# Complex-state attention: another order of VectorE's step, bf16 value parts, and table sums at other steps

### What is the reference?

```python
kv = jnp.einsum('blhi,blhj->blhij', k, v)
mag = jnp.abs(phazor)
ph = (phazor / mag * jnp.exp(-mag)).astype(jnp.complex64)
t = jnp.arange(length, dtype=jnp.float32)[:, None, None, None]
prog = jnp.power(ph[None], t)
filt = prog * phazor_init[None]
n = 2 * length
filt_fft = jnp.fft.fft(filt, n=n, axis=0)
kv_fft = jnp.fft.fft(kv.astype(jnp.complex64), n=n, axis=1)
conv = jnp.fft.ifft(filt_fft[None] * kv_fft, axis=1)[:, :length]
last = jnp.broadcast_to(last_conv_init[None], (batch, H, DQKV, DQKV))
conv_with_past = conv + last[:, None] * prog[None] * ph[None, None]
out_h = jnp.einsum('blhi,blhij->blhj', q, conv_with_past.real)
```

### What was edited?

VectorE's step becomes scan(n), with_q(n - 1), turn(n), carry(n), make_u, where it was scan(n), turn(n), with_q(n - 1), make_u, carry(n). In heads 2 to 7 the values are no longer an f32 operand of the fill: TensorE and ScalarE first split the head's 32 value rows into three bf16 parts, one below the other (96 rows), by spreading the rows into a PSUM bank, copying them to bf16, and taking the copied part off again; the fill then multiplies a bf16 pick of 96 rows by the three parts. The split of head h is made in steps 5 to 7 of head h - 3 (that of head 2 in steps 0 to 2), with three copies on ScalarE for each head. GpSimd's table sums stand at other steps, and the near terms of the first four heads are summed in head 5 where they were in head 3.

```diff
--- before.py
+++ after.py
@@ -40,6 +40,8 @@
 STRIDE = 2
 BLOCKS = SPAN // STRIDE
 HEAD_GROUP = DIM // WIDTH
+SPREAD = 3
+PARTS = SPREAD * WIDTH
 PHZ_LOADS, NEAR_LOADS = 11, 11
 
 
@@ -441,15 +443,15 @@
                                 ).then_inc(self.ready, 1)
 
 
-def lay_on_lanes(copy, laid, own):
+def lay_on_lanes(copy, laid, own, rows=DIM):
 
     half = DIM // 2
     copy(laid[:, 0:TILES // 2, :].rearrange("p t (a c) -> p (t a) c", c=WIDTH),
-         own[:, 0:WIDTH // 2].unsqueeze(2).broadcast_to([DIM, WIDTH // 2, WIDTH]))
+         own[:, 0:WIDTH // 2].unsqueeze(2).broadcast_to([rows, WIDTH // 2, WIDTH]))
     crossed = own[:, WIDTH // 2:WIDTH].rearrange("p (t x a) -> p t x a", x=2, a=PER_TILE // 2)
     for x in range(2):
         ins = copy(laid[:, TILES // 2:TILES, (1 - x) * half:(2 - x) * half].rearrange("p t (a c) -> p t a c", c=WIDTH),
-                   crossed[:, :, x, :].unsqueeze(3).broadcast_to([DIM, TILES // 2, PER_TILE // 2, WIDTH]))
+                   crossed[:, :, x, :].unsqueeze(3).broadcast_to([rows, TILES // 2, PER_TILE // 2, WIDTH]))
     return ins
 
 
@@ -466,6 +468,16 @@
     COLUMNS = 4
     by_column = [column * (TILES // COLUMNS) + within for within in range(TILES // COLUMNS) for column in range(COLUMNS)]
     steps = HEADS * SPANS
+    NEAR_HEADS = (5, HEADS - 1)
+    SPLIT_AHEAD, SPLIT_FROM = SPREAD, 5
+
+    def split_bank(h):
+
+        return ACC_BANK if h == 2 else KQ_BANK
+
+    def taken_of(h):
+
+        return SPREAD * (h - 1)
 
     def v_bank(n):
 
@@ -493,6 +505,7 @@
 
     with ExitStack() as ctx:
         s = Stage(nc, ctx, "phz", g.chapter)
+        triple_rows = s.sb("triple_rows", [DIM, PARTS])
         k_rep = [s.sb(f"k_rep{p}", [DIM, FRAMES]) for p in range(2)]
         q_rep = [s.sb(f"q_rep{p}", [DIM, SPANNED]) for p in range(2)]
         u = [s.sb(f"u{p}", [DIM, TILES, SPANNED]) for p in range(2)]
@@ -506,18 +519,20 @@
         near_c = s.sb("near_c", [DIM, STRIDE, LANE_TILES, PER_TILE])
         near_re, near_im = (s.sb(n, [DIM, LANE_TILES]) for n in ("near_re", "near_im"))
         v_rows = [s.sb(f"v_rows{group}", [DIM, FRAMES]) for group in range(2)]
+        v_parts = [s.sb(f"v_parts{p}", [PARTS, FRAMES], BF16) for p in range(SPREAD)]
         near_same = s.sb("near_same", [DIM, 2, FRAMES])
         near_last = s.sb("near_last", [DIM, 2, ODD])
         (pads_set, k_filled, k_read, q_filled, q_read, rows_filled, rows_read, late_rows_read, picks_laid, v_filled, u_done, drive_done, decay_ready,
          scanned, carry_step, turned, z_ready, q_done, summed, out_copied, projected, table_step,
          levels_ready, odd_made, odd_ready, drives_made, added, paired, near_step,
-         same_done, same_summed, same_out, last_summed, last_out, drives_ready, crossed_even, crossed_odd) = (s.sem(n) for n in (
+         same_done, same_summed, same_out, last_summed, last_out, drives_ready, crossed_even, crossed_odd,
+         v_left, v_taken) = (s.sem(n) for n in (
              "pads_set", "k_filled", "k_read", "q_filled", "q_read", "rows_filled", "rows_read", "late_rows_read", "picks_laid",
              "v_filled", "u_done", "drive_done",
              "decay_ready", "scanned", "carry_step", "turned", "z_ready", "q_done", "summed", "out_copied", "projected",
              "table_step", "levels_ready", "odd_made", "odd_ready", "drives_made", "added", "paired",
              "near_step", "same_done", "same_summed", "same_out", "last_summed", "last_out",
-             "drives_ready", "crossed_even", "crossed_odd"))
+             "drives_ready", "crossed_even", "crossed_odd", "v_left", "v_taken"))
         crossed = (crossed_even, crossed_odd)
         rows_ready = (rows_read, late_rows_read)
         block = g.chapter.block
@@ -548,8 +563,8 @@
                     wait_from(pe, k_read, h)
                 else:
                     pe.wait_ge(q_read, h - 1)
-                    pe.wait_ge(rows_ready[0 if h < HEAD_GROUP else 1], 1)
-                    wait_from(pe, last_out, (h - 2) // HEAD_GROUP)
+                    pe.wait_ge(rows_ready[0], 1)
+                    wait_from(pe, v_taken, taken_of(h) if h > SPLIT_AHEAD - 1 else 0)
                 nc.tensor.matmul(g.ps[:, KQ_BANK if h >= 2 else ACC_BANK, 0:FRAMES], g.wk[:, h, :], g.normed[:, 0:FRAMES],
                                  start=True, stop=True).then_inc(k_filled, 1)
 
@@ -557,8 +572,9 @@
                 pe.wait_ge(k_read, min(h + 2, HEADS))
                 wait_from(pe, q_read, h)
                 if h:
-                    pe.wait_ge(rows_ready[0 if h < HEAD_GROUP - 1 else 1], 1)
-                wait_from(pe, last_out, (h - 1) // HEAD_GROUP)
+                    pe.wait_ge(rows_ready[0], 1)
+                if h == HEADS - 1:
+                    pe.wait_ge(last_out, 1)
                 nc.tensor.matmul(g.ps[:, KQ_BANK if h else ACC_BANK, 0:FRAMES], g.wq[:, h, :], g.normed[:, 0:FRAMES],
                                  start=True, stop=True).then_inc(q_filled, 1)
 
@@ -566,14 +582,35 @@
                 h, t = divmod(n, TILES)
                 group, k = divmod(h, HEAD_GROUP)
                 if t == 0:
-                    pe.wait_ge(rows_ready[group], 1)
-                    if h == 2:
+                    if h < 2:
+                        pe.wait_ge(rows_ready[group], 1)
+                    else:
                         pe.wait_ge(picks_laid, 1)
-                rows = slice(k * WIDTH, (k + 1) * WIDTH) if h > 1 else slice(0, DIM)
-                pick = (g.lane_pick if h > 1 else g.head_pick[k])[rows, t, :]
+                        pe.wait_ge(v_taken, taken_of(h))
+                pick, rows = (g.head_pick[k], v_rows[group]) if h < 2 else (g.lane_pick, v_parts[h % SPREAD])
                 wait_from(pe, u_done, n - 1 if n < TILES else n)
-                nc.tensor.matmul(g.ps[:, v_bank(n), 0:FRAMES], pick, v_rows[group][rows, :],
+                nc.tensor.matmul(g.ps[:, v_bank(n), 0:FRAMES], pick[:, t, :], rows[:, :],
                                  start=True, stop=True).then_inc(v_filled, 1)
+
+            def spread_rows(h):
+
+                group, k = divmod(h, HEAD_GROUP)
+                own = slice(k * WIDTH, (k + 1) * WIDTH)
+                pe.wait_ge(rows_ready[group], 1)
+                if h == 2:
+                    pe.wait_ge(k_read, 2)
+                    pe.wait_ge(q_read, 1)
+                else:
+                    pe.wait_ge(q_read, h - 1)
+                nc.tensor.matmul(g.ps[0:PARTS, split_bank(h), 0:FRAMES], triple_rows[own, :], v_rows[group][own, :],
+                                 start=True, stop=True).then_inc(v_left, 1)
+
+            def take_off(h, part):
+
+                pe.wait_ge(picks_laid, 1)
+                pe.wait_ge(v_taken, taken_of(h) - SPREAD + part)
+                nc.tensor.matmul(g.ps[0:PARTS, split_bank(h), 0:FRAMES], g.minus[:, :], v_parts[h % SPREAD][:, :],
+                                 start=False, stop=True, skip_group_check=True).then_inc(v_left, 1)
 
             def add_blocks(n):
 
@@ -624,7 +661,8 @@
             def sum_same(group):
 
                 pe.wait_ge(same_done, HEAD_GROUP * (group + 1))
-                pe.wait_ge(q_read, min((group + 1) * HEAD_GROUP + 1, HEADS))
+                pe.wait_ge(q_read, NEAR_HEADS[group] + 2 if group == 0 else HEADS)
+                pe.wait_ge(v_taken, taken_of(HEADS - 1))
                 sum_near(group, 0, same_k, FRAMES, same_summed)
 
             def sum_last(group):
@@ -675,13 +713,19 @@
                     fill_k(h + 2)
                 if c == 3 and h + 1 < HEADS:
                     fill_q(h + 1)
-                if c == 5 and h == 1:
+                if c == 4 and h == 1:
                     fill_rows(1)
-                if h % HEAD_GROUP == HEAD_GROUP - 1:
+                split, step_of = (2, c) if n < SPREAD else (h + SPLIT_AHEAD, c - SPLIT_FROM)
+                if split < HEADS and 0 <= step_of < SPREAD:
+                    if step_of == 0:
+                        spread_rows(split)
+                    else:
+                        take_off(split, step_of)
+                if h in NEAR_HEADS:
                     if c == 5:
-                        sum_same(h // HEAD_GROUP)
+                        sum_same(NEAR_HEADS.index(h))
                     if c == 7:
-                        sum_last(h // HEAD_GROUP)
+                        sum_last(NEAR_HEADS.index(h))
                 if c in (2, 4) and h:
                     begin = (c - 2) // 2 * COLUMNS
                     sum_rows(h - 1, by_column[begin:begin + COLUMNS])
@@ -734,6 +778,14 @@
                 nc.scalar.activation(v_rows[1][:, :], g.ps[:, KQ_BANK, 0:FRAMES], ACT.Identity, bias=g.v_rows_bias[:, 1:2]
                                      ).then_inc(late_rows_read, 1)
 
+            def take_part(h, part):
+
+                act.wait_ge(v_left, taken_of(h) - SPREAD + part + 1)
+                if part == 0:
+                    wait_from(act, v_filled, (h - SPREAD + 1) * TILES)
```

(54 more changed lines are left out.)

### What did one profiled run look like?

One profiled execution on the slowest core, in us unless ns is written; L12 is line 12 of the kernel. 1 busy time (PEld: TensorE's weight loads), 2 busy tenths in 40 slices (PEclk: granted clock), 3 DMA queues, 4 the chain that ended last, 5 costly groups with the idle time before them and its releaser, 6 DMA issues. The chain is left out here.

```text
span 637.1 us, 11196 instructions; the slowest of 8 cores (629.0 to 637.1 us)
## 1 busy us (share of the span) xinstructions
PE 533.4 (84%) x4121; PEld 311.8 (49%) x4121; DVE 464.3 (73%) x889; ACT 305.6 (48%) x712; POOL 261.9 (41%) x291
## 2 busy tenths in 40 slices
PE   6869989899899779994688889999888477879993
PEld 4634445444454446562334336788633211257882
DVE  7567999999999984746999994578562899723211
ACT  4461865644650005337556550533225599965540
POOL 5897899988875721005666650111210000000000
PEclk9798999999999999887588888899969755598997
DMA  6003100010010004900000000000070000000000
GB/s 150 13 1 93 56 14 14 3 25 3 1 25 2 2 2 131 290 2 1 0 1 1 0 2 0 1 2 2 1 231 36 0 1 1 1 0 1 1 1 12
DMA packets 10872, 17.86 MB, mean 28 GB/s; under 512 B 4321, under 2 KB 9410, under 8 KB 10050
## 3 DMA queue, kind: packets, MB, share of 16 engines
q1 hardware_dynamic: 10818, 17.15, 9.1%
HBM read 15.45 MB, written 0.19 MB: 25 GB/s over the span
## 5 line engine op out<-in xcount | busy, mean ns | idle before, releaser
L800 POOL TENSOR_TENSOR phz_driven<-phz_u,phz_drive 128x736 f32<-128x736 f32 x64 | 103.3, 1617 | 22.9 <-PE ps L587 20.3
L603 PE MATMUL ps<-phz_back,ident 64*64 64x184 f32 x1024 | 54.4, 326 | 15.6 <-DVE phz_z L959 15.2
L920 DVE TENSOR_TENSOR_SCAN ps<-phz_decays,ps 128x400 f32<-128x400 f32 x64 | 63.7, 995 | 2.8 <-DVE ps L943 0.2
L587 PE MATMUL ps<-phz_driven,ident 64*64 64x184 f32 x1024 | 57.3, 337 | 8.5 <-POOL phz_driven L800 6.3
L1360 POOL TENSOR_TENSOR ssm_h<-ssm_u,ssm_b_lane 128x734 f32<-128x734 f32 x31 | 50.6, 1633 | 26.3 <-ACT ssm_b_lane L1336 26.3
L934 DVE TENSOR_TENSOR phz_back<-ps,phz_turn 128x736 f32<-128x736 f32 x64 | 59.1, 924 | 2.2
L2025 PE MATMUL ps<-wave_wav,wave_pick 128*32 128x367 f32 x256 | 40.5, 778 | 20.5 <-ACT wave_wav L2051 20.5
L196 ACT ACTIVATE phz_prod<-phz_turn,phz_starts 128x46 f32<-128x46 f32 x224 | 51.9, 331 | 9.2 <-POOL phz_turn L133 9.2
L587 PEld LDWEIGHTS ps<-phz_driven,ident 64*64 64x64 f32 x1024 | 33.8, 132 | 43.7 <-issue 22.3
L1281 PE MATMUL ps<-ssm_hc,ident 128*128 128x367 f32 x128 | 55.1, 564 | 0.0
L1438 DVE TENSOR_TENSOR_SCAN ssm_h<-ps,ssm_h 128x734 f32<-128x734 f32 x32 | 53.5, 1676 | 0.9 <-POOL ssm_h L1360 0.8
(11 more groups left out here) (443 smaller groups left out, 983.9 us busy)
## 6 DMA issues: line engine op xcount, KB each, us to landing
moe_w<-in_moe_w SPq DMA_DIRECT2D x4, 2048.0 KB
moe_w<-in_moe_w SPq DMA_DIRECT2D x2, 1024.0 KB, 6.8
phz_drive<-phz_drive SPq DMA_DIRECT2D x16, 92.0 KB, 2.2
phz_wk<-in_wk_w SPq DMA_DIRECT2D x1, 512.0 KB
phz_wq<-in_wq_w SPq DMA_DIRECT2D x1, 512.0 KB
moe_gamma<-in_moe_gamma SPq DMA_DIRECT2D x1, 512.0 KB
moe_b<-in_moe_b SPq DMA_DIRECT2D x1, 512.0 KB
tok_w<-in_tok_kernel SPq DMA_DIRECT2D x1, 256.0 KB, 3.7
```

The source lines that it names most:

```text
L587: ins = nc.tensor.matmul(rows_of_blocks()[to * HALF:(to + 1) * HALF, x, :, :, TERMS:].rearrange("p a k c -> p k a c"), g.ident[rows, rows] ...
L603: ins = nc.tensor.matmul(out[to * HALF:(to + 1) * HALF, :].rearrange("p (a c) -> p a c", c=SPAN), g.ident[rows, rows], back[n % 2][rows, x ...
L800: nc.gpsimd.tensor_tensor(driven[n % 2][:, :, :, :], u[h % 2][:, :, c * SPAN:(c + 1) * SPAN].unsqueeze(1).broadcast_to(shape), g.drive_tab ...
L920: nc.vector.tensor_tensor_scan(g.ps[:, STATE_BANK, 0:2 * SCANNED], decays[n // SPANS % 2][:, :, :, :].rearrange("p t k c -> p (t k c)"), b ...
```

### How long did it take before?

| | before |
|---|---|
| time, median of 2 runs | 639.32 us |
| profiled execution, own time | 638.92 us |
| its span on the slowest core (core 3) | 637.1 us |
| TensorE matmul busy | 533.4 us (84%) |
| VectorE busy | 464.3 us (73%) |
| ScalarE busy | 305.6 us (48%) |
| GpSimd busy | 261.9 us (41%) |
| mean granted TensorE clock, core 3 | 0.873 |

### Faster or slower?

The edit cost 3.1% of the run time.

The changed kernel takes 659.45 us (median) where the kernel before takes 639.23 us; the ratio is 1.0306, with a 95% interval of 1.0276 to 1.0337. With the runs of a second, slower state left out, as in the ratio, the medians are 658.35 and 638.73 us, 19.6 us apart. The forecast was 632 us, with 640 as its upper end.

A forecast was written before the change was run, and what follows sets the result against it. VectorE was taken to set the pace in heads 2 to 7, TensorE nearly full, GpSimd the limit behind. Gains of 2 and 8 us less charges of 2 and 1 gave 7 us, so 632 us, range 624 to 640.

The forecast's parts named there:

- room behind them: GpSimd after the first heads, busy 64.46 of 80 us: forty later steps gain 0.2 us each, 8 us.
- the sum: Whole kernel: 2 us gained in the first three heads and 8 us later, less charges of 2 and 1: 7 us.
- The limit of 2.78 us a step: GpSimd from 60 to 120 us, busy 55.52 of 60: first three heads gain only about 0.1 us a step, 2 us.
- the shorter step: VectorE in heads 2 to 7: two hand-overs to a dependent neighbour removed, 0.11 us each, 3.01 to 2.79 us a step.
- 3 us of charges: Value-part coupling of ScalarE and TensorE: 2 us lost at the start and 1 us in step 6.
- as forecast with 0.3: TensorE's value fill: 0.88 us in f32 falls to 0.3 at one pass, freeing over 0.5 us a step.
- a second such place: Step 6: the same coupling of ScalarE's part copies with TensorE as at the start, charged 1 us.
- The rival: In-order queues wait at each head's fifth to seventh step, 0.8 us and more; 645 us; over 2% slower given 0.06.

### Why was the prediction wrong?

The main cause first. The change moves the steps at which GpSimd takes up the table sums and the near keys (the products of keys and queries for the near terms), most of them one to three steps earlier, and with them the step at which ScalarE starts the drive products, one earlier. These steps alone, put into the kernel before, made it 4.0% slower (658.82 against 633.33 us). With only these steps put back, the changed kernel was as fast as the kernel before (ratio 0.9991, interval 0.9973 to 1.001). GpSimd works through its queue in order. The drive sums, the odd sums and the near keys each need a result of ScalarE (the drive products, the odd products, the copy of the query), and ScalarE's queue is held in turn by matmuls of TensorE's own step. When GpSimd comes to such an item too early it stands still, and the drive of the next step stands behind it; TensorE then has no blocks to add and VectorE cannot carry. GpSimd's idle time for ScalarE at these three places was 13.1 us before and 37.0 us after, and VectorE's wait for the blocks rose from 4.1 to 36.9 us. With the moved steps put back that wait was 16.9 us; the 20.0 us between the two are the size of the loss. The table levels, which the change moved one to three steps later, were not run alone; no loss was seen in the steps that hold them.

**The step that failed: GpSimd was judged by its busy share.** The prediction read 55.52 busy of 60 us in the first heads and 64.46 of 80 later, and concluded a limit in the first heads and room behind them. It never asked what the moved sums wait for. Room in busy time says nothing on whether an input is ready. The moved steps were the part of the diff that decided the result, and the sum had no term for them: it put at nothing what measured some 20 us. The limit of 2.78 us a step that it read for the first heads did not hold either, since steps of head 1 without a wait took 2.72 us.

**The waits replace one another.** With the near keys alone put back the ratio stayed at 1.0288, with the two drive sums alone at 1.025 (on another chip), with both at 1.0147, with everything put back at 0.9991. When one wait was removed another grew: with the drive sums back, GpSimd's wait before the near keys rose from 15.9 to 23.3 us; with the near keys back as well, the odd sums waited 12.7 us for their products, 3.3 in the changed kernel. In that last case the odd sums and the near keys also fell into one step, and two such steps of 7.51 us, in place of 2.8, held 9.4 of the some 10 us that were still lost. So the price of each place cannot be read from its own idle row; it had to be run.

**VectorE's step: the mechanism was right, the size nearly.** The prediction took 2.79 us for a step in place of 3.01, because two instructions would no longer follow directly the one whose result they need; a step of the changed kernel without a wait takes 2.72. In this trace the product with the query starts 0.89 us after a scan that lasts 0.98, and the turn, which needs the scan, started 1.04 us after a scan of 1.00: 0.13 us saved at this hand-over. The Trainium skill, page VectorE: DVE Perf Modes, section The DRAIN you can't avoid, says that the next instruction doesn't start until the pipeline is empty. It adds that one which is not held starts earlier. The turn's start agrees with the first, the product's with the second.

**But the saved time hardly reached the end.** The prediction credited 10 us to the shorter step, against 3 us of charges. With the new order alone in the kernel before, the time was 637.63 against 640.04 us, ratio 0.9977 (0.9928 to 1.0025). There TensorE was full: four of a head's eight steps, those with a key or query fill or row sums, took 3.2 to 3.5 us, the others mostly 2.7, and the carry waited 18.7 us in all. The value parts do relieve TensorE: a fill shows 0.33 us in bf16 where it showed 0.88 in f32, as forecast with 0.3. Yet order and parts together, without the moved steps, gave ratio 0.9991. One profile of each shows where the gain went. In heads 2 to 5 most steps took 2.7 to 2.9 us, as forecast, and these heads 95.6 us in place of 98.2; but the seventh steps of heads 3 and 5 took 5.09 and 5.86 us, where GpSimd waited 1.95 and 3.57 us for the query copy and the carry 2.27 and 2.60 us for the blocks. Heads 0 and 1 took 58.8 us in place of 56.0, and 54.0 with the new order alone.

**The charges for the parts were too small.** The prediction charged 2 us at the start and 1 us for a second such place. At the start the first part copy delays ScalarE's products for head 1, which run from 43.90 to 51.3 us in place of 36.23 to 43.6. From the scan of step 0 to that of step 4 the changed kernel took 17.6 us and the kernel before 18.2, but the kernel before with the new order alone 16.0: the parts cost 1.6 us there, about what was charged. The second place cost more than its 1 us: in head 1 the parts bring the late value rows one step forward, TensorE stood 2.04 us for the query copy, and with the moved steps put back the sixth step took 7.19 us where it took 3.23 with the new order alone. Over heads 0 and 1 the parts cost 4.8 us in these two profiles, against 3 charged.

**The rival was named with the wrong trigger.** As its way to be slower the prediction had the in-order queues of ScalarE, GpSimd and TensorE waiting for one another at each head's fifth to seventh step, where the value split is made, with 0.8 us a head and 645 us in all. Such chains are what happened, but taking the split out altogether left the loss at ratio 1.0342, and the old order of VectorE left it at 1.032. The trigger was the moved steps, and their cost, some 2.5 us a head over eight heads, was three times the one named.

### What carries over to other kernels?

When a diff moves an item within an in-order queue, list for it the instruction that makes its input, the queue which that instruction stands in, and the step in which that queue is released; an item that moves too near its producer holds up everything behind it, whatever the engine's busy share is. Before crediting a shorter step on one engine, look for the step in which the next engine is already full. Where several early waits lie in one queue, undoing one shows little, since the next takes over; undo them all first, then add them back.

### What did the runs show of the hardware?

A wait of a few microseconds also costs afterwards, through TensorE's clock. Busy time by stretch in the changed kernel (PE, PEld, DVE, ACT, POOL, then the granted clock) around its longest wait:

```profile
78.00:84.00 6.00, 4.45 (x68) 2.41 (x68) 6.00 (x12) 6.00 (x27) 4.28 (x7) 1.00 0.01 3
84.00:86.00 2.00, 0.00 (x0) 0.00 (x0) 0.47 (x1) 2.00 (x9) 0.00 (x0) 0.97 0.33 71
86.00:92.00 6.00, 5.66 (x43) 2.49 (x43) 1.11 (x3) 4.07 (x17) 5.72 (x8) 0.50 0.04 9
```

The same stretch in the timelines of PE and DVE:

```profile
86.03 1.59 PE L649 MATMUL ps<-normed,phz_wv 128*128 128x367 f32 x2 [3.15 <-ACT phz_q_rep L766]
...
89.32 1.50 PE L624 MATMUL ps<-phz_driven,ident 64*64 64x184 f32 x16 [0.31 <-POOL phz_driven L855]
...
90.89 0.21 DVE L998 TENSOR_TENSOR ps<-ps,phz_carry 128x32 f32<-128x32 f32 x1 [6.42 <-PE ps L624]
```

TensorE was idle for 3.15 us for the query copy; from 86 to 92 us the granted clock was 0.50, the level of 1.2 GHz, where it had been at 2.4, and the block sums that show 0.89 us elsewhere took 1.50. VectorE's carry waited 6.42 us there, twice TensorE's idle time; the rest is mostly the value rows, row sums and blocks that TensorE worked off first, at the lower clock. The Trainium skill, page TensorE: Matmul & The Clock Gate, section HAM oscillation, describes such a fall to the lower level after an idle gap; by that rule a chain of waits is dearer than the waits themselves, and this trace agrees.
